# Three software-pipelined chains: one hand-over for the whole step replaced by one hand-over for each chain, with new turn tables for the full step

**Profile.** The page is one execution under the profiler, slowest core; times in us unless marked ns, Lnnn a source line. Parts: engine busy times, 40 slices in busy tenths (PEclk is TensorE's granted clock), DMA queues, the critical chain, the costliest instruction groups (busy, mean ns, idle before and its releaser), DMA issues.

```text
span 5869.7 us, 85071 instructions
## 1 busy us (share of the span) xinstructions
PE 5087.4 (87%) x30880; PEld 3883.0 (66%) x30880; DVE 4246.5 (72%) x9788; ACT 2870.7 (49%) x6658; POOL 1642.0 (28%) x513
## 2 busy tenths in 40 slices
PE   5576998979899897989989798998979899898877
PEld 3454776757677675867767586776758677675645
DVE  3367787877778787777878777787877778776743
ACT  1234554545555454555545455554545555454433
POOL 2042423223142322314232231423223142322310
PEclk6778999999999999999999999999999999999989
DMA  1000000000000000000000000000000000000000
GB/s 41 13 1 9 1 7 10 1 16 1 16 1 7 10 1 16 1 16 1 7 10 1 16 1 16 1 7 10 1 16 1 16 1 7 10 1 9 1 9 2
DMA packets 76766, 45.05 MB, mean 8 GB/s; under 512 B 7306, under 2 KB 75892, under 8 KB 76276
## 3 DMA queue, kind: packets, MB, share of 16 engines
q1 hardware_dynamic: 76276, 38.76, 2.5%
HBM read 36.65 MB, written 2.10 MB: 7 GB/s over the span
## 4 chain that ended last, share of the span: by engine, by line
PE 65%; DVE 18%; issue 6%; DMA 5%; POOL 3%; ACT 3%; SPq 1%; DVEq 0%; ACTq 0%; POOLq 0%
PE ps L1914 12%; PE ps L1904 12%; PE ps L1894 6%; DMA area<-in_ctx 4%; PE ps L1258 4%; DVE area L1677 4%; PE ps L835 3%; PE ps L826 3%; PE ps L1615 3%; PE ps L416 3%; POOL area L1470 2%; PE ps L497 2%; PE ps L1239 2%; DVE area L1311 2%; PE ps L1250 2%
## 5 line engine op out<-in xcount | busy, mean ns | idle before, releaser
L1963 DVE CUSTOM_DVE_ANT_0 area<-ps,area 128x512 f32<-128x512 f32 (+1 forms) x1024 | 697.2, 681 | 539.5 <-PE ps L1914 535.1
L1914 PE MATMUL ps<-kvT,area 128*128 128x512 f32 (+1 forms) x2048 | 1005.5, 573 | 75.9 <-DVE area L1963 74.0
L1904 PE MATMUL ps<-area 128*128 128x128 f32 (+1 forms) x7680 | 1026.2, 278 | 19.2 <-DVE area L1983 19.0
L1904 PEld LDWEIGHTS ps<-area 128*128 128x128 f32 (+1 forms) x7680 | 947.9, 193 | 39.1 <-DVE area L1983 27.4
L1470 POOL TENSOR_TENSOR area<-area 128x2048 f32<-128x2048 f32 x128 | 576.0, 4500 | 1355.3 <-DVE area L1375 794.1
L2059 ACT ACTIVATE area<-ps 128x512 f32<-128x512 f32 (+1 forms) x1024 | 583.4, 570 | 728.1 <-PE ps L1894 723.2
L1759 POOL TENSOR_TENSOR area<-area 128x1024 f32<-128x1024 f32 x128 | 303.9, 2396 | 1411.9 <-ACT area L1715 716.4
L1894 PEld LDWEIGHTS ps<-ident,area 128*128 128x128 f32 (+1 forms) x3840 | 464.0, 143 | 345.8 <-issue 162.9
L1894 PE MATMUL ps<-ident,area 128*128 128x128 f32 (+1 forms) x3840 | 605.5, 278 | 44.6 <-ACT area L2059 21.7
L1486 POOL TENSOR_TENSOR area<-area 128x2048 f32<-128x2048 f32 x96 | 469.1, 4892 | 523.9 <-DVE area L1399 385.4
L1081 ACT ACTIVATE area<-ps,area 128x256 f32<-128x256 f32 (+1 forms) x624 | 288.9, 469 | 572.3 <-DVE area L1032 572.3
(11 more groups left out here) (378 smaller groups left out, 9232.4 us busy)
## 6 DMA issues: line engine op xcount, KB each, us to landing
area<-in_ctx SPq DMA_DIRECT2D x32, 768.0 KB
e_mask<-in_mask_BxS_bf SPq DMA_DIRECT2D x16, 200.1 KB, 3.3
X<-in_x SPq DMA_DIRECT2D x16, 128.0 KB, 2.1
out<-X SPq DMA_DIRECT2D x16, 128.0 KB, 1.8
area<-in_ctx SPq DMA_DIRECT2D x32, 32.5 KB
kvT<-in_L_ffn_Wq SPq DMA_DIRECT2D x1, 512.0 KB
area<-in_L_ffn_Wk SPq DMA_DIRECT2D x1, 512.0 KB
f_we<-in_L_ffn_We SPq DMA_DIRECT2D x1, 512.0 KB
```

Of the source, the lines that this page charges most:

```text
L1904: m = pe.matmul(pf[:, 2, 0:P], SE.pT[g % E_RING][0:erows(t), t % 4, :], SE.kv[0:erows(t), t, :], start=t == 0, stop=t == ET - 1)
L1914: pe.matmul(pf[:, 0, 0:hi - lo], SE.q[:, h, P * i:P * i + P], kvT[0][:, lo:hi], start=True, stop=True)\
L1963: mark(v, "vector", v.tensor_tensor_reduce(out=z.s[n % 2][:, lo:hi], in0=pf[:, 0, 0:hi - lo], in1=z.neg[:, lo:hi], scale=1.0, scalar=z.mx[ ...
```

**Starting point.**

- median of 3 executions: 5870.94 us (5870.15 to 5876.82)
- the profiled execution's own time: 5871.48 us
- span in the profile: 5869.7 us
- PE busy: 5087.4 us (87%), 30880 matmuls
- PE weight load busy: 3883.0 us (66%)
- DVE busy: 4246.5 us (72%), 9788 instructions
- ACT busy: 2870.7 us (49%)
- POOL busy: 1642.0 us (28%)
- mean granted TensorE clock: 0.938 of full speed

**Task.**

```python
x = _layernorm(x + _L0_attn_ref(x, ...))             # A: local window attention + latent attention
x = _layernorm(x + _L0_xattn_ref(x, ctx_1024, ...))  # B: 3 rounds of slot attention over ctx, with a GRU
x = _layernorm(x + _L0_ffn_ref(x, ...))              # C: attention of 16 heads with top-2 expert values
x = _layernorm(x + _L1_attn_ref(x, ...))             # D: selective state-space scan
x = _layernorm(x + _L1_xattn_ref(ctx_1024, x, mask_BxS2_bf1, ...))  # E: 8-head attention over ctx and x
x = _layernorm(x + _L1_ffn_ref(x, ...))              # F: top-1 of 8 experts
return x
```

**Patch.**

`end_step` goes. Each chain has its own `step_done` semaphore, its own range of cleared semaphores and its own set of open semaphores. On each engine a chain waits for its own opening in its first piece (`opened`) and drains and reports in its last (`closed`); the branch back to the loop's start now lies between the last `closed` and the first `opened`. SyncE hands over the chains in the order a, c, e. The tables of the full step ("ace", and the same again for "last") are new on all four engines; those of "ac" and "ce" stay.

Each turn table is cut to its first and last lines; the tables of "last" are changed in the same words. The edits on VectorE, ScalarE and GpSimd behind their `Fori` are the same as on TensorE.

```diff
     "ace": {
         "tensor":
-            "e2 c2 e3 c1 e3 c1 a2 c2 e1 c5 e1 c1 e4 a2 e3 a1 e1 a1 e1 a1 e1 c1 e4 c2 e3 a1 e1 c1 e2 a1 c1 "
...
-            "e2 a1 e9 c2 a1 e1 a1 c1 e2 a1 e4 a1 e1 c2 a1 e1 c1 e2 c1 a1 e1 a4 c2 a1 c1 a1 c1 a2 e2 a3 e1 "
-            "a1 e1 a1 e2 a1",
+            "e4 c2 a2 c1 e4 c1 a2 e1 c1 e5 c1 e2 c2 e1 c2 e1 c1 a1 e1 c1 e1 a1 e4 a1 e3 c1 e5 a1 e2 a1 c2 "
...
+            "a1 e1 c1 a1 e2 c1 e6 c2 a2 e1 a1 e1 c1 a1 e1 c1 a9 e1 a1 e2 a3 e2 a1 e1 a2",
         "vector":
-            "c2 e5 c3 e2 c2 e1 c2 e1 c2 e1 c2 e1 c2 a2 c2 a1 c2 a1 c2 a1 c9 e2 c1 e2 a1 e2 a2 c1 e2 c1 a1 "
...
-            "a1 c1 a1 c1 a1 e6 a1 e1 a1 e1 a1 e5 a1 e2 a1 e1 a1 e1 a1 e1 a1 e1 a1 e3 a3 e2 a1 e1 a1 e2 a6",
+            "e3 c2 e2 c1 a5 c6 e3 c2 e2 c2 e1 a1 c2 e1 c2 a1 c2 e1 c6 e2 c5 e4 a1 e2 c1 e2 a2 e2 c2 a1 e2 "
...
+            "e1 a1 e6 a1 e1 a1 e4 a1 e1 a2 e2 a1 e3 a11",
         "scalar":
-            "e8 c5 e3 c2 e1 c6 e3 a3 c1 e1 a1 e1 c2 e1 a1 e1 a1 c1 e1 c1 e1 c2 e3 c2 a2 e1 c2 e1 c2 e1 a1 "
...
-            "e1 c1 e1 c1 a1 e1 c1 a1 e2 a2 e2 a2 e3 c2 a1 e2 a10 e2 a2",
+            "e7 c3 e1 c1 e3 c1 e1 c2 a2 e1 a1 e2 c6 e3 a1 c1 e2 a1 e1 a1 c2 e2 c2 e3 c1 e1 c1 e1 c2 e4 c2 "
...
+            "a10 e2 a2",
-        "pool": "c4 a2 c2 a1 c1 a1 c2 a1 c1 a1 c2 a1 c11 h2",
+        "pool": "c3 a2 c3 a1 c1 a1 c2 a1 c4 a2 c10 h2",
...
@@ -187,17 +185,24 @@
         def sem(name):
             return ctx.enter_context(nc.semaphore(name))
 
-        s_x = sem("x_loaded")
-        s_ctx = sem("context_loaded")
+        s_done = {"e": sem("step_done_e")}
         s_mask = sem("mask_loaded")
         s_ectx = sem("late_context_loaded")
         s_out = sem("x_stored")
-        s_step_done = sem("step_done")
+        s_done["c"] = sem("step_done_c")
+        s_done["a"] = sem("step_done_a")
+        s_x = sem("x_loaded")
+        s_ctx = sem("context_loaded")
         marks = Marks(sem, known)
-        step_sems = [s_x, s_ctx, s_mask, s_ectx, s_out, s_step_done, *marks.round_sems]
-        cleared = range(step_sems[0].num, step_sems[-1].num + 1)
-        assert [s.num for s in step_sems] == list(cleared)
         at, done = marks.at, marks.done
+
+
+        of_chain = {chain: [s for key, s in marks.sems.items() if key[0] in letters] for chain, letters in (("a", "AB"), ("c", "CD"), ("e", "EFH"))}
+        cleared = {"a": [[s_done["a"], s_x, s_ctx], of_chain["a"]], "c": [[s_done["c"]], of_chain["c"]],
+                   "e": [[s_done["e"], s_mask, s_ectx, s_out], of_chain["e"]]}
+        for ranges in cleared.values():
+            for sems in ranges:
+                assert [s.num for s in sems] == list(range(sems[0].num, sems[-1].num + 1)) if sems else True
 
         banks = ctx.enter_context(nc.psum_tensor("ps", [P, 8, BANK], F32))
         pa, pc, pf = banks[:, 0:2, :], banks[:, 2:5, :], banks[:, 5:8, :]
@@ -248,7 +253,8 @@
         s_pool = sem("positions_made")
         s_id = sem("identity_made")
         ENGINES = ("tensor", "vector", "scalar", "pool")
-        s_open = {engine: sem(f"step_open_{engine}") for engine in ENGINES}
+        CHAINS = {"a": ENGINES[:3], "c": ENGINES, "e": ENGINES[:3]}
+        s_open = {(chain, engine): sem(f"step_open_{chain}_{engine}") for chain, engines in CHAINS.items() for engine in engines}
         x_in = w["x"].rearrange("b (t p) d -> b p t d", p=P)
         x_out = out.rearrange("b (t p) d -> b p t d", p=P)
 
@@ -2211,53 +2217,80 @@
             yield
             yield from norm_scalar(a, "F", 2)
 
-        def end_step(eng, engine):
-            eng.drain().then_inc(s_step_done, 1)
-            eng.wait_ge(s_open[engine], 1)
-            eng.sem_clear(s_open[engine])
+
+
+
+        def opened(eng, chain, engine):
+            eng.wait_ge(s_open[chain, engine], 1)
+            eng.sem_clear(s_open[chain, engine])
+
+        def closed(eng, chain):
+            eng.drain().then_inc(s_done[chain], 1)
 
 
 
 
         def ab_tensor(pe, first):
+            if not first:
+                opened(pe, "a", "tensor")
             yield from a_tensor(pe, first)
             yield from b_tensor(pe)
+            closed(pe, "a")
 
         def ab_vector(v, ahead, first):
+            if not first:
+                opened(v, "a", "vector")
             yield from a_vector(v, ahead, first)
             yield from b_vector(v, ahead)
-
-        def ab_scalar(a):
+            closed(v, "a")
+
+        def ab_scalar(a, first):
+            if not first:
+                opened(a, "a", "scalar")
             yield from a_scalar(a)
             yield from b_scalar(a)
+            closed(a, "a")
 
         def cd_tensor(pe):
+            opened(pe, "c", "tensor")
             yield from c_tensor(pe)
             yield from d_tensor(pe)
+            closed(pe, "c")
 
         def cd_vector(v, ahead):
+            opened(v, "c", "vector")
             yield from c_vector(v)
             yield from d_vector(v, ahead)
+            closed(v, "c")
 
         def cd_scalar(a):
+            opened(a, "c", "scalar")
             yield from c_scalar(a)
             yield from d_scalar(a)
+            closed(a, "c")
 
         def cd_pool(g):
+            opened(g, "c", "pool")
             yield from c_pool(g)
             yield from d_pool(g)
 
         def ef_tensor(pe):
+            opened(pe, "e", "tensor")
             yield from e_tensor(pe)
             yield from f_tensor(pe)
+            closed(pe, "e")
 
         def ef_vector(v):
+            opened(v, "e", "vector")
             yield from e_vector(v)
             yield from f_vector(v)
+            closed(v, "e")
 
         def ef_scalar(a):
+            opened(a, "e", "scalar")
             yield from e_scalar(a)
             yield from f_scalar(a)
+            closed(a, "e")
 
 
 
@@ -2279,7 +2312,7 @@
 
         def step_scalar(a, names):
             marks.begin()
-            weave(TURNS[names]["scalar"], **of(names, e=ef_scalar(a), c=cd_scalar(a), a=ab_scalar(a)))
+            weave(TURNS[names]["scalar"], **of(names, e=ef_scalar(a), c=cd_scalar(a), a=ab_scalar(a, names == "a")))
 
         def step_pool(g, names):
             marks.begin()
@@ -2287,6 +2320,9 @@
             if "c" in parts:
                 parts["h"] = h_pool(g)
             weave(TURNS[names]["pool"], **parts)
+            if "c" in parts:
+                closed(g, "c")
+                closed(g, "e")
 
         def step_sync(sp, names, newest):
 
@@ -2310,16 +2346,29 @@
             if "e" in parts:
                 sp.wait_ge(*at("F.x1"))
                 sp.dma_start(x_out[newest - 2], X[2][:, :, :]).then_inc(s_out, 16)
-            if more:
-                sp.wait_ge(s_ctx, 64 if names == "a" else 32)
-                sp.wait_ge(s_x, 32 if names == "a" else 16)
+            if "a" in parts:
+                if more:
+                    sp.wait_ge(s_ctx, 64 if names == "a" else 32)
+                    sp.wait_ge(s_x, 32 if names == "a" else 16)
+                sp.wait_ge(s_done["a"], 3)
+                hand_over(sp, "a", more)
+            if "c" in parts:
+                sp.wait_ge(s_done["c"], 4)
+            if "a" in parts or "c" in parts:
+                hand_over(sp, "c", "a" in parts)
             if "e" in parts:
                 sp.wait_ge(s_out, 16)
-            if names != STEPS[-1]:
-                sp.wait_ge(s_step_done, 4)
-                sp.sem_clear(cleared)
-                for engine in ENGINES:
-                    sp.drain().then_inc(s_open[engine], 1)
+            if "c" in parts:
+                sp.wait_ge(s_done["e"], 4 if "e" in parts else 1)
+                hand_over(sp, "e", True)
+
+        def hand_over(sp, chain, goes_on):
+            for sems in cleared[chain]:
+                if sems:
+                    sp.sem_clear(range(sems[0].num, sems[-1].num + 1))
+            if goes_on:
+                for engine in CHAINS[chain]:
+                    sp.drain().then_inc(s_open[chain, engine], 1)
 
         def load_context(sp, tiles, src, loaded):
@@ -2361,11 +2410,8 @@
                 if names == "ace":
                     with g.Fori(0, FULL):
                         step_pool(g, names)
-                        end_step(g, "pool")
                 else:
                     step_pool(g, names)
-                    if names != STEPS[-1]:
-                        end_step(g, "pool")
 
         @block.vector
         def _(v):
...
@@ -2419,11 +2459,8 @@
                 if names == "ace":
                     with pe.Fori(0, FULL):
                         step_tensor(pe, names)
-                        end_step(pe, "tensor")
                 else:
                     step_tensor(pe, names)
-                    if names != STEPS[-1]:
-                        end_step(pe, "tensor")
 
         return marks
 
```

More of the change, by code:

```diff
@@ L2388, in _ @@
                         step_vector(v, names)
-                        end_step(v, "vector")
                 else:
                     step_vector(v, names)
```

(5 more changed lines are left out.)

**Predicted.** The prediction took TensorE to set the pace within a step, with nothing working at its end. From 5871 us it took 44 us for the ends and 7 us for the tables: 5820 us, range 5770 to 5862 us.

**Outcome.** The edit saved 0.56% of the run time.

The changed kernel takes 5838.12 us (5832.19 to 5847.28, 5 executions) against 5870.94 us before: ratio 0.9944, 95% interval 0.9932 to 0.9957, or 33 us less. Measured again beside other kernels it took 5830.11 us (5820.56 to 5848.71, 4 executions), ratio 0.9935, 0.9914 to 0.9956.

A forecast was written before the change was run, and what follows sets the result against it.

The forecast's parts named there:

- 44 us to the hand-over: At 17 step ends: 2.6 us net saved at each, 44 us in all.
- 7 us to the new order: In the full steps' reordered tables: another 0.5 us saved a step, 7 us, unsure in sign.
- a common end stays although the openings are by chain: At a full step's end: big engines begin with chain e, opened last after chain a, so steps overlap little; no size.
- 2.6 us of branch back: At step ends: VectorE's own branch back and clear now run before the opening is waited for, saving 2.6 us each.
- the store of X is hidden: At step ends: the X store goes out ahead of eleven last pieces of chain a, hiding 1.0 us.
- ten openings and more clears in place of four: At step ends: SyncE's extra openings and clears, and engines' added waits, clears and drains, cost about 1 us.
- The way to the other side: Inside 14 full steps: new order leaves TensorE waiting 4 us more each, +56 us, ending at 5883 us; slower 0.08.

**Why the prediction was right in its number and wrong in its reasons.**

The measured 5838 us lies 18 us above the predicted 5820 us, in the range and on the forecast side. But the forecast gave 44 us to the hand-over and 7 us to the new order. Measured one at a time they gave 14.5 and 39 us, and together 33 us. That the sum of the forecast, 51 us, came near was luck: one term was three times too large and the other more than five times too small.

**Main cause of the measured gain: the new turn tables.** With the new tables alone and the old common end the kernel took 5833.67 us, 0.9931 of before (0.9914 to 0.9948): all of the gain. With the new hand-over alone and the old tables it took 5857.78 us, 0.9975. In the 14 full steps the new order takes 29.1 us of idle time off TensorE (465.4 to 436.3 us). The forecast's size for it, 0.5 us a full step, was off: 39 us over 14 full steps is 2.8 us a step, and the two profiles show 1.7 us a step inside the full steps (4784.5 and 4761.0 us). The other 10 us between these two spans lie ahead of and behind them, where the tables are the old ones: 3.1 us ahead, and 6.9 us behind, where the granted clock was 0.93 against 0.92.

Which part of the order does it is known for a small part only. The new order issues the store of the result X earlier, so at a common end SyncE clears 0.16 us after chain a and not 1.04 us, and the first matmul comes 0.9 us earlier; how much of that reaches the time isn't measured. Each half of the new order spliced to the other half of the old one took 5991 and 5995 us, and the loss shows around the seam, where VectorE was busy only 12.4 and 3.6 us of 20.

**That a common end stays although the openings are by chain: right.** All three big engines begin with a piece of chain e, and SyncE opens e last. In the changed kernel's timeline nothing of the new step starts before chain a's last piece on VectorE; TensorE follows 1.3 us behind it, released by SyncE.

**That 2.6 us of branch back come out of each of 17 ends: right for TensorE, wrong for VectorE, and counted too often.** In these kernels every engine branches back after its own last piece. TensorE is done 3.9 us before VectorE (3966.3 and 3970.2 us), so its branch is hidden: from chain a's last piece to the first matmul it was 5.2 us and is 1.3 us. VectorE has the last piece of all, so its branch still lies behind it: its idle time fell from 4.4 to 3.4 us only. With the loop written out it fell to 1.3 us, which shows that 2.1 us of the rest are the branch. The Trainium skill, "Runtime: NRT & Kernel Launch", section "Instruction fetch mechanics", says that a taken branch to a target that isn't loaded makes the engine wait for its instructions; the traces agree, as an end without a branch cost VectorE 1.8 us before where one with a branch cost 4.4 us. The end without a branch, behind the loop, in the kernel before (timeline):

```profile
5357.85 0.60 DVE L314 TENSOR_SCALAR handed<-res,lnt 128x128 f32<-128x128 f32 x2
5360.23 1.11 PE L1851 MATMUL ps<-ident,area 128*128 128x128 f32 x4 [5.11 <-SPq L2322]
5360.28 0.29 DVE L1360 COPY X<-handed 128x256 f32<-128x256 f32 x1 [1.82 <-SPq L2322]
```

Those 4.4 us stand at the loop's 12 branches back, not at all 17 ends. This row was in the trace of the kernel before and would have cut the term to 12 ends. Measured, the hand-over gave 14.5 us with the old tables, not the 44 us of the sum; and of the 15.3 us between the two profiles only 7.5 us lie in the full steps, 0.5 us a step.

**Why 3.7 us at each end became 0.5 us a step.** The forecast took every microsecond saved at the end as one off the total. Two things stood against it. First, TensorE's own order: with the old tables and the new hand-over the first matmul came 1.4 us after chain a on the mean of 12 ends, before 5.2 us, but the first transposes of chain c, which need VectorE's copy, came at 3.8 instead of 6.1 us. Second, the clock: TensorE idled 23.4 us less in the full steps and was busy 15.9 us longer, as 208.8 us of its work ran at 1.2 GHz where it had been 181.6 us. The length of the clock's low stretch decides as much as the length of the pause: in the changed kernel's two kinds of step the clock rose 4.7 or 8.6 us after the first matmul, and the one with the late rise and a second fall took 340.9 us where the other took 338.1 us. The Trainium skill, "TensorE: Matmul & The Clock Gate", section "What's actually happening", says that the clock's monitor runs by itself and doesn't start with the work, so that the same kernel warms up at different points; the two kinds of step of one program agree with that.

**That the store of X is hidden, worth 1.0 us: right in effect.** In the changed kernel the store took 3.4 us to land in the median where it took 1.8 us before, and landed 1.0 us after chain a. But SyncE was busy with clears and openings until then, and at an end where the store had landed 0.5 us before chain a's last piece TensorE started no earlier than 1.25 us after that piece. On the mean of the 12 ends the store costs at most 0.2 us.

**That ten openings and more clears in place of four cost 1 us: right in kind.** No row stood behind this estimate. The traces show SyncE at them without a pause for 1.2 us after chain a. At the end where the loop is left, with the new tables and the store landed, TensorE starts 0.64 us after chain a with four openings and 1.25 us with ten: 0.6 us. So this cost stands where the store's wait stood.

**The opening by chain itself gave nothing.** A common end whose wait stands behind the branch back took 5856.01 us with the old tables (0.9975), the same as the openings by chain. With the new tables it took 5820.32 us (0.9908), and the changed kernel beside it 5830.11 us (0.9935). The two gains, tables and branch, add up without openings by chain (0.9931 x 0.9975 = 0.9906) and fall short with them: 0.9944 and 0.9935 in two measurements, both with intervals that exclude 0.9906. With the new tables in place the hand-over by chain added nothing that can be told from zero (5838 and 5830 us against 5834 us). What the traces show beside that is the clock. The changed kernel's executions run from 5820.56 us at 0.938 to 5848.71 us at 0.933, those of the common end with the wait ahead from 5817.79 to 5823.53 us at 0.938 to 0.939. In the changed kernel's first profile 8 of 14 full steps were of the long kind, in its second 3 of 14; five steps at about 3.3 us are 16 us, and the spans differ by 5836.3 - 5818.8 = 17.5 us. The profile of the common end with the wait ahead has three steps above 341 us as well. So whether openings by chain bring more long steps is not shown, and as the intervals of the two kernels measured side by side overlap, their cost is likely and not proved.

**The way to the other side, an order that leaves TensorE waiting 4 us more a step: wrong.** With the new tables alone TensorE idled 29.1 us less in the full steps.

**What to carry to other kernels.**

Where a loop's step ends in a meeting of all engines, put the wait for the next step behind the branch back: an edit of a few lines, with which the engines that finish early have their branch done while the last one still works. Time a new order and a new synchronisation apart before giving the gain to either; here the order was worth 39 us and the synchronisation 15, the two together 33, and a hybrid of two good orders was 2% slower than both. Before crediting an earlier start of TensorE, look at the granted clock behind it and at what the engine's own order makes wait next. Before calling a transfer the last thing at a meeting, look at what the engine that waits for it was doing until it landed.

**What the runs showed of the hardware that was not expected.**

The branch back of a loop costs VectorE 2.1 to 2.6 us (idle 4.4 us at an end with it and 1.8 us without in the kernel before; 3.4 and 1.3 us in the changed kernel with the loop and with it written out). One program's equal steps come in two lengths, 338 and 341 us, with 23.9 or 30.7 us of each at the clock's lower level; its executions spread over 28 us, half a per cent, with mean clocks of 0.938 to 0.933. An earlier start of TensorE after a pause is in good part paid back by slower matmuls: 23.4 us less idle time came with 15.9 us more busy time. SyncE took 1.2 us for six clears and ten openings. The store of X, 128 KB, took 3.4 us to land in the median in the changed kernel and 1.8 us before, and SyncE's issue of it 1.2 us in the median against 0.4 us. Its place just behind the load of X[0] doesn't explain that: at the same distance of 0.56 us it took 2.0 us with the new tables and the old end, and at 0.42 us 2.1 us with the loop written out. What slowed it stays open.
